# Rounds of six steps instead of four in TensorE's hand-written order, from step 72 on

## The chip, the cores and the metric

The kernel runs on one core of a Trainium2 chip. A core has five engines that run their own instruction streams and meet at semaphores: TensorE (PE, matmuls into PSUM), ScalarE (ACT, exponentials and copies), VectorE (DVE), GpSimd (POOL) and SyncE (SP, which issues DMAs). The metric is device microseconds of one execution, as a median of several. Times in the text are microseconds (us) unless marked ns.

## What is computed

A decoder layer with norms behind each part: chunked self-attention, cross-attention to a context of 1601 rows, and a mixture of experts (8 experts, the best 2 per token weighted, and one shared). There are 4 batches of 256 tokens with 128 channels; attention has 16 heads of 8 channels. Cut to its frame:

```python
x = _layernorm(x + _L0_attn_ref(x, ...))                  # chunks of 128 tokens
x = _layernorm(x + _L0_xattn_ref(x, ctx_1024, ctx_1024, ...))
x = _layernorm(x + _L0_ffn_ref(x, ...))
# cross-attention: softmax(q k / sqrt(8)) v over 1601 context rows, per head
# experts: out = sum_e w_e * swiglu_e(x) + swiglu_shared(x)
# swiglu: h = x @ w1; h * sigmoid(h) * (x @ w2) @ w3
```

## The kernel before

The change concerns the second half of the kernel, in which cross-attention and the experts run interleaved.

**Steps.** Cross-attention goes by batch, by group of 4 heads and by tile of 128 context rows: KT = 13 tiles make a group, STEPS = 52 steps a batch, ALL = 208 steps the whole. Step m has three parts. `cross_scores(m)` (L679) is 4 bf16 matmuls into two PSUM banks, 2*(m%2) and the next, and so waits for the exponential of step m-2. `cross_exp(m)` (L932, ScalarE) turns these two banks into `probs`. `cross_values(m)` (L694) multiplies `probs` by the values, 4 heads side by side in four column groups of PE, into one bank (O_BANK), and adds over the 13 steps of a group; it waits for exp(m). At a group's end ScalarE copies that bank out (`copy_cross_o`, L941), and the next group's first values wait for the copy.

**Jobs.** Other work hangs on step numbers in the table CROSS_JOBS: of each batch the transposes of the attention output (`turn_o`, L597; `turn_n`, L606), its projection (`out`, L614, followed by a residual and the norm, seeded on VectorE and finished on POOL), `turn_y` (L701), the gate (L710) and its exponential. Then come the experts' pieces, one on each of 54 steps from MOE_START on. Each of the 9 experts (the shared one first) has 4 hidden pieces (L723; pieces 1 and 2 fill one bank with x w1, pieces 3 and 4 another with x w2) and 2 output pieces (L734), and an expert's output pieces stand behind the next expert's hidden pieces. Between them ScalarE takes a tanh of the first bank (L898) and VectorE makes two products (L1274, L1280); VectorE adds each output to `xs` (L1290, L1296). In the text, batches are numbered from 0.

**The ring.** All of these jobs share three PSUM banks, taken in turn: a job's `claim` waits until what stood in its bank three claims ago has been copied out.

**The order.** PE's order is written out by hand in rounds of four steps: two scores, the values of the four steps before, two scores, four steps' jobs. If these four steps of values belong to two groups, the round is split: values of the old group, two steps' jobs, values of the new group, two scores, two steps' jobs. ScalarE runs the exponentials of a round in order, the copy of a finished group behind the first pair (`copy_slot`), and the round's jobs behind the fourth. VectorE and POOL run their parts by step number. SyncE loads a group's keys when the scores of three groups before are done. Steps from 208 on hold jobs alone.

Of the kernel before, what the change touches and what calls it, by code (L numbers as in the profile page):

```python
# [17 lines left out]
KT = -(-L // 128)  # L18
# [18 lines left out]
STEPS = G * KT  # L37
ALL = B * STEPS
# [19 lines left out]
ON_SCALAR = 6  # L58


MOE_START = (STEPS + 20, 2 * STEPS + 24, 3 * STEPS + 30, 4 * STEPS + 32)


def cross_jobs():
    jobs = {}

    def add(m, *job):
        jobs.setdefault(m, []).append(job)

    add(1, "turn_n", 1, B - 1)  # L70
    add(3, "out", 1, B - 1)
    for n in range(6, 4 * B):
        if n > 6:
            add((7 * n - 37) // 2, "keys", n)
        add((7 * n - 33) // 2, "values", n)
    for b in range(1, B):
        add(3 + 9 * b, "turn_x", b)
        add(5 + 9 * b, "queries", b)
        add(9 + 9 * b, "bound", b)
    add(40, "gap", 1)  # L80
    add(43, "exact2", 1)
    for b in range(B):
        at = STEPS * (b + 1)
        late = b == B - 1
        add(at + 1, "turn_o", 2, b)
        add(at + 5, "turn_n", 2, b)
        add(at + 8, "out", 2, b)
        add(at + (22 if late else 16), "turn_y", b)
        add(at + (25 if late else 20), "gate", b)
        add(at + (29 if late else 23), "gate_exp", b)  # L90
        m = MOE_START[b]
        for i in range(E + 2):
            if i <= E:
                for piece in range(4):
                    add(m, "hidden", b, i, piece)
                    m += 1
            if i >= 1:
                for piece in range(2):
                    add(m, "expert_out", b, i - 1, piece)
                    m += 1  # L100
    return jobs


CROSS_JOBS = cross_jobs()
LAST = max(CROSS_JOBS) + 1

# [28 lines left out]


def copy_slot(q):
    return 4 * ((KT * q + KT - 1) // 4 + 1)


def build(nc, x, xT, ctxT, w_self, w_cross, b_col, b_row, bv_col, w_moe, gate_w, consts, out):
    ctx = ExitStack()
    with ctx:
# [66 lines left out]
        at = 384  # L210
        hmask_cross, at = cst[:, at:at + H], at + H
        hmask_spot, at = cst[:, at:at + H], at + H
        hmask_inter, at = cst[:, at:at + H], at + H
        iota, at = cst[:, at:at + E], at + E
        blocks, at = cst[:, at:at + 8], at + 8
        minus, at = cst[:, at:at + 8], at + 8
# [256 lines left out]
        def _(pe):  # L473
# [189 lines left out]
            def cross_scores(m):  # L663
                issued[0] = m + 1
                q, k = divmod(m, KT)
                b, g = divmod(q, G)
                s = q % SLOTS
                if k == 0:
                    pe.wait_ge(kst_ready[s], 16 * PARTS * PARTS * (q // SLOTS + 1) + (16 if s else 0))
                if k == 0 and g == 0:  # L670
                    pe.wait_ge(q_stacked[b % 2], 16 * (PARTS * PARTS + PARTS) * (b // 2 + 1))
                if m == 0:
                    pe.wait_ge(k_rows, 1)
                if m < 2:
                    pe.wait_ge(s1_exp, U - 1 + m)
                else:
                    pe.wait_ge(exp_done, m - 1)
                for j in range(HG):
                    last = pe.matmul(ps[0:LK[k], 2 * (m % 2) + j // 2, (j % 2) * S:(j % 2 + 1) * S], kst[0:ROWS, s, j, 128 * k:128 * k + LK[k]], qst[0:ROWS, b % 2, HG * g + j, :], start=True, stop=True)  # L679
                last.then_inc(scored, 1)  # L680
# [46 lines left out]
            def expert_piece(b, i, piece):  # L727
# [7 lines left out]
                if piece == 1:  # L735
                    last.then_inc(filled[PLACE[name][0]], 1)

            pieces = {"keys": keys, "values": values, "means": means, "bv": bias_row, "inter": inter_scores, "turn_o": turn_o, "turn_n": turn_n, "out": project_out,
                      "turn_x": turn_x, "queries": queries, "bound": bound2, "gap": gap2, "turn_y": turn_y, "gate": gate, "gate_exp": lambda b: None,
                      "inter_exp": lambda: None, "norm1": lambda: None, "exact2": exact_maxima2, "hidden": hidden_piece, "expert_out": expert_piece}  # L740
# [18 lines left out]
            def scores_of(*steps):  # L759
                for m in steps:  # L760
                    if m < ALL:
                        cross_scores(m)

            def values_of(steps):
                for m in steps:
                    cross_values(m)

            def jobs_of(*steps):
                for m in steps:
                    for name, *which in CROSS_JOBS.get(m, []):  # L770
                        pieces[name](*which)

            for m in range(0, LAST, 4):
                scores_of(m, m + 1)
                behind = [v for v in range(m - 4, m) if 0 <= v < ALL]
                first_group = behind[0] // KT if behind else 0
                values_of([v for v in behind if v // KT == first_group])
                rest = [v for v in behind if v // KT != first_group]
                if rest:
                    jobs_of(m, m + 1)  # L780
                    values_of(rest)
                    scores_of(m + 2, m + 3)
                    jobs_of(m + 2, m + 3)
                else:
                    scores_of(m + 2, m + 3)
                    jobs_of(m, m + 1, m + 2, m + 3)


        @block.scalar
        def _(sc):  # L790
# [109 lines left out]
            def nothing(*_):  # L900
                pass

            pieces = {"inter_exp": inter_exponent, "exact2": nothing, "norm1": nothing, "keys": keys_out, "values": values_out, "means": means_out, "bv": nothing, "inter": nothing, "turn_o": nothing, "turn_n": turn_n_out, "out": nothing,
                      "turn_x": turn_x_out, "queries": queries_out, "bound": bound_out, "gap": nothing, "turn_y": turn_y_out, "gate": nothing, "gate_exp": gate_exponent,
                      "hidden": tanh_out, "expert_out": nothing}
# [18 lines left out]
            def cross_exp(m):  # L924
                k = m % KT
                sc.wait_ge(scored, m + 1)
                if m < NP:
                    sc.wait_ge(s1_av, U)
                    sc.wait_ge(shift_split, 1)
                else:  # L930
                    sc.wait_ge(av_done, m - NP + 1)
                sc.activation(probs[0:LK[k], m % NP, :], ps[0:LK[k], 2 * (m % 2):2 * (m % 2) + 2, :].rearrange("p b n -> p (b n)"), ACT.Exp, scale=SCALE).then_inc(exp_done, 1)  # L932

            def copy_cross_o(q):
                b, g = divmod(q, G)
                sc.wait_ge(av_done, KT * (q + 1))
                if g == 0:
                    until_filled(sc, (*before("turn_o", 2, b), 1))
                if q == 0:
                    sc.wait_ge(o_copied, TICKS)  # L940
                sc.activation(osb[:, b % 2, g, :], ps[:, O_BANK, 0:S], ACT.Copy).then_inc(o2_copied, 1)  # L941

            for m in range(0, LAST, 4):
                for pair in (m, m + 2):
                    for step in (pair, pair + 1):
                        if step < ALL:
                            cross_exp(step)
                    for q in range(U):
                        if pair == copy_slot(q):
                            copy_cross_o(q)  # L950
                for step in range(m, m + 4):
                    for name, *which in CROSS_JOBS.get(step, []):
                        pieces[name](*which)


        @block.vector
        def _(ve):
# [344 lines left out]
            def nothing(*_):  # L1302
                pass
# [19 lines left out]
        def _(po):  # L1323
# [64 lines left out]
            def nothing(*_):  # L1388
                pass
# [77 lines left out]
```

## Time and profile before

| | |
|---|---|
| median of 3 runs | 431.84 us (430.96 to 432.47) |
| profiled execution | 429.53 us |
| its span, first to last instruction | 427.7 us |
| PE busy | 382.9 us, 90% of the span |
| ScalarE busy | 268.5 us, 63% |
| VectorE busy | 188.7 us, 44% |
| POOL busy | 94.5 us, 22% |

A busy PE is not a PE at its peak: ends of matmuls are modelled, and a row's duration overlaps the next row's start a little. So blocks of PE's timeline are best compared from start to start. The granted clock is PE's clock as a share of its full 2.4 GHz.

### The profile page before, as it was taken

Reading aid. Unit: us, or ns where it says so; the run is one execution under the profiler, and the core shown is the slowest. Engines: PE = TensorE matmul, PEld = TensorE weight load, DVE = VectorE, ACT = ScalarE, POOL = GpSimd, SP = SyncE. Lnnn points to the kernel's source line nnn. Section 1 sums busy time; section 2 is a strip of 40 time slices with the busy share of each in tenths; the row PEclk is TensorE's granted clock in tenths of the full one; section 3 lists DMA queues with packets and bytes.
Section 4 is the critical chain, followed back from the end, with each engine's and each line's share of the span. In section 5 each row is a group of like instructions: output and inputs, shape, how many; then the busy total and the mean of one; then the engine's idle time right before and its main releaser. Section 6 shows DMA issues by size and latency. Waiting matters only on the chain.

```text
span 427.7 us, 9995 instructions
## 1 busy us (share of the span) xinstructions
PE 382.9 (90%) x3950; PEld 265.4 (62%) x3950; DVE 188.7 (44%) x538; ACT 268.5 (63%) x341; POOL 94.5 (22%) x214
## 2 busy tenths in 40 slices
PE   5798797979997788899999999999899999989993
PEld 2686575555563454566677766657676666667792
DVE  2777667557876001041223324222232412257776
ACT  3774454666777777767777777877677787612220
POOL 8939526611230003000000303000030120012300
PEclk9999899999999999999999999999999999999997
DMA  7311753675664989555525534052324000000000
GB/s 245 99 59 59 111 121 89 91 179 176 186 97 99 111 151 130 139 85 84 89 45 73 78 51 77 14 74 48 52 41 62 2 14 2 2 0 2 12 2 12
DMA packets 22711, 32.76 MB, mean 77 GB/s; under 512 B 2712, under 2 KB 15960, under 8 KB 22616
## 3 DMA queue, kind: packets, MB, share of 16 engines
q1 hardware_dynamic: 22256, 31.91, 39.4%
q8 instruction: 32, 0.52, 0.5%
q10 hardware_dynamic: 408, 0.20, 0.3%
q14 instruction: 15, 0.12, 0.1%
HBM read 23.58 MB, written 5.44 MB: 68 GB/s over the span
## 4 chain that ended last, share of the span: by engine, by line
PE 71%; DVE 8%; issue 7%; ACT 7%; DMA 4%; SPq 1%; DVEq 0%; ACTq 0%
PE ps L694 22%; PE ps L679 18%; PE ps L723 12%; PE ps L734 6%; ACT probs L932 5%; DMA kst<-key_parts 3%; PE ps L573 3%; PE ps L521 2%; PE ps L477 1%; PE ps L585 1%; PE ps L513 1%; DVE mid L1274 1%; DMA xsT<-in_xT 1%; ACT mid L898 1%; SPq L366 1%
## 5 line engine op out<-in xcount | busy, mean ns | idle before, releaser
L932 ACT ACTIVATE probs<-ps 128x1024 f32<-128x1024 f32 (+1 forms) x208 | 200.9, 1025 | 75.2 <-PE ps L679 74.7
L679 PE MATMUL ps<-qst,kst 96*128 96x256 bf16 (+1 forms) x832 | 112.1, 274 | 12.0 <-ACT probs L932 10.4
L679 PEld LDWEIGHTS ps<-qst,kst 96*128 96x128 bf16 (+1 forms) x832 | 74.6, 99 | 54.0 <-ACT probs L932 29.6
L694 PE MATMUL ps<-probs,vst 128*9 128x256 f32 (+1 forms) x1664 | 101.8, 380 | 2.3 <-issue 2.1
L723 PE MATMUL ps<-xsT,late 128*128 128x256 f32 x288 | 73.0, 384 | 4.0 <-DVE mid L1274 2.7
L694 PEld LDWEIGHTS ps<-probs,vst 128*9 128x9 f32 (+1 forms) x1664 | 39.7, 90 | 46.6 <-issue 15.9
L313 POOL TENSOR_TENSOR root<-rstd 128x2 f32<-128x2 f32 x30 | 6.5, 218 | 248.5 <-DVE rstd L1139 239.8
L1274 DVE SCALAR_TENSOR_TENSOR mid<-mid,ps 128x512 f32<-128x512 f32 x36 | 24.8, 688 | 78.2 <-ACT mid L898 78.2
L723 PEld LDWEIGHTS ps<-xsT,late 128*128 128x128 f32 x288 | 50.1, 190 | 12.3 <-DVE mid L1274 3.6
L898 ACT ACTIVATE mid<-ps 128x512 f32<-128x512 f32 x36 | 21.6, 600 | 30.9 <-PE ps L723 30.9
L734 PE MATMUL ps<-late,mid 128*128 128x128 f32 x288 | 39.2, 277 | 1.4 <-DVE mid L1280 1.0
L734 PEld LDWEIGHTS ps<-late,mid 128*128 128x128 f32 x288 | 36.6, 191 | 5.0 <-DVE mid L1280 1.8
L1280 DVE SCALAR_TENSOR_TENSOR mid<-mid,ps 128x512 f32<-128x512 f32 x36 | 24.8, 688 | 28.9 <-PE ps L723 27.0
L1296 DVE SCALAR_TENSOR_TENSOR xs<-ps,gw,xs 128x128 f32<-128x128 f32 x64 | 19.4, 345 | 24.5 <-PE ps L734 24.2
L1341 POOL TENSOR_TENSOR late<-late 128x400 bf16<-128x400 f32 (+1 forms) x16 | 15.1, 941 | 44.4 <-DVE late L1071 38.2
L849 ACT ACTIVATE probs<-ps 128x1024 f32<-128x1024 f32 x16 | 15.6, 1021 | 10.4 <-PE ps L573 7.1
L573 PE MATMUL ps<-kst 64*128 64x128 f32 x256 | 17.7, 292 | 2.6 <-DVEq L1036 2.6
L1333 POOL TENSOR_SCALAR kst<-probs,cst 128x256 f32<-128x256 f32 x32 | 19.5, 623 | 1.2 <-ACT probs L798 1.1
L573 PEld LDWEIGHTS ps<-kst 64*128 64x128 f32 x256 | 16.1, 200 | 4.7 <-issue 4.5
L1375 POOL TENSOR_SCALAR xs<-xs,mv,rstd 128x128 f32<-128x128 f32 x20 | 16.2, 819 | 1.1
L513 PE MATMUL ps<-late,wcross 128*128 128x400 f32 (+1 forms) x32 | 13.9, 517 | 0.8 <-DVE late L1061 0.4
L521 PE MATMUL ps<-wcross,late 128*128 128x128 f32 (+1 forms) x104 | 14.6, 279 | 0.0
(155 smaller groups left out, 311.2 us busy)
## 6 DMA issues: line engine op xcount, KB each, us to landing
kst<-key_parts SPq DMA_DIRECT2D x144, 100.1 KB
key_parts<-late SPq DMA_DIRECT2D x12, 300.0 KB, 3.8
late<-in_w_moe SPq DMA_DIRECT2D x9, 384.0 KB, 17.3
late<-in_ctxT SPq DMA_DIRECT2D x4, 800.5 KB, 11.8
qst<-qparts SPq DMA_DIRECT2D x33, 64.0 KB
key_parts<-late SPq DMA_DIRECT2D x4, 300.8 KB, 4.0
kst<-kst SPq DMA_DIRECT2D x2, 300.4 KB
xsT<-in_xT SPq DMA_DIRECT2D x1, 512.0 KB, 3.8
```

The costliest lines, as they stand in the source:

```text
L521: last = pe.matmul(ps[0:LK[t], into, i * D:(i + 1) * D], ctxs[:, b % 2, 128 * t:128 * t + LK[t]], wcross[:, 2, :], start=True, stop=True)
L573: last = pe.matmul(ps[:, 2 * (u % 2) + t, at:at + 128], km[64 * t:64 * t + 64, b % 2, 2 * g + a, c * 128:(c + 1) * 128], qm[64 * t:64 * t ...
L679: last = pe.matmul(ps[0:LK[k], 2 * (m % 2) + j // 2, (j % 2) * S:(j % 2 + 1) * S], kst[0:ROWS, s, j, 128 * k:128 * k + LK[k]], qst[0:ROWS, ...
L694: last = pe.matmul(ps[32 * j:32 * j + VW, O_BANK, 0:S], vst[0:LK[k], b, k, HG * g + j, :], probs[0:LK[k], m % NP, j * S:(j + 1) * S], star ...
L723: last = pe.matmul(ps[:, bank(name), f * S:(f + 1) * S], moe_w[:, e, a * F + f * 128:a * F + (f + 1) * 128], xsT[:, b * S:(b + 1) * S], st ...
L734: last = pe.matmul(ps[:, bank(name), piece * D:(piece + 1) * D], hidden[:, k % 2, f * S + piece * 128:f * S + (piece + 1) * 128], moe_w[:, ...
L898: sc.activation(gated[:, k % 2, :], ps[:, bank(("hidden", b, i, 0)), :], ACT.Tanh, scale=0.5).then_inc(tanh_done, 1)
L932: sc.activation(probs[0:LK[k], m % NP, :], ps[0:LK[k], 2 * (m % 2):2 * (m % 2) + 2, :].rearrange("p b n -> p (b n)"), ACT.Exp, scale=SCALE ...
L1274: ve.scalar_tensor_tensor(gated[:, k % 2, :], gated[:, k % 2, :], 1.0, ps[:, src, :], ALU.add, ALU.mult).then_inc(free, 1)
L1280: ve.scalar_tensor_tensor(hidden[:, k % 2, :], gated[:, k % 2, :], 0.5, ps[:, src, :], ALU.mult, ALU.mult).then_inc(free, 1)
L1296: last = ve.scalar_tensor_tensor(xs[:, t, :], ps[:, src, p * D:(p + 1) * D], gw[:, t, EXPERTS[i]:EXPERTS[i] + 1], xs[:, t, :], ALU.mult, A ...
L1333: last = po.tensor_scalar(km[:, b % 2, i, :], kf1[:, b * S:(b + 1) * S], blocks[:, i:i + 1], minus[:, i:i + 1], ALU.mult, ALU.add)
```

## The change

From step 72 on the rounds have six steps: two scores, the six values of the round before, two scores, the jobs of the first three steps, two scores, the jobs of the last three. Where the values belong to two groups, the first three steps' jobs go between the two parts of the values. Rounds up to step 71 stay as they are. ScalarE runs the first three steps' jobs behind the fourth exponential of a round and the others behind the sixth. Batch 1's experts start at step 132 instead of 128, and the jobs behind a batch's attention count from the first round that starts at or behind the batch's end (108 instead of 104 for batch 1, 210 instead of 208 for batch 3).

```diff
-MOE_START = (STEPS + 20, 2 * STEPS + 24, 3 * STEPS + 30, 4 * STEPS + 32)
+CYCLES = [(m, 4) for m in range(0, 72, 4)] + [(m, 6) for m in range(72, 306, 6)]
+
+
+def cycle_after(v):
+    return min(m for m, _ in CYCLES if m > v)
+
+
+MOE_START = (STEPS + 20, 2 * STEPS + 28, 3 * STEPS + 30, 4 * STEPS + 32)
...
-        at = STEPS * (b + 1)
+        at = cycle_after(STEPS * (b + 1) - 1)
...
 def copy_slot(q):
-    return 4 * ((KT * q + KT - 1) // 4 + 1)
+    return cycle_after(KT * q + KT - 1)
...
-            for m in range(0, LAST, 4):
+            before_it = 0
+            for m, n in CYCLES:
+                if m >= LAST:
+                    break
+                half_way = m + n // 2
                 scores_of(m, m + 1)
-                behind = [v for v in range(m - 4, m) if 0 <= v < ALL]
+                behind = [v for v in range(m - before_it, m) if v < ALL]
                 first_group = behind[0] // KT if behind else 0
                 values_of([v for v in behind if v // KT == first_group])
                 rest = [v for v in behind if v // KT != first_group]
                 if rest:
-                    jobs_of(m, m + 1)
+                    jobs_of(*range(m, half_way))
                     values_of(rest)
-                    scores_of(m + 2, m + 3)
-                    jobs_of(m + 2, m + 3)
-                else:
-                    scores_of(m + 2, m + 3)
-                    jobs_of(m, m + 1, m + 2, m + 3)
-
+                scores_of(m + 2, m + 3)
+                if not rest:
+                    jobs_of(*range(m, half_way))
+                scores_of(*range(m + 4, m + n))
+                jobs_of(*range(half_way, m + n))
+                before_it = n
...
-            for m in range(0, LAST, 4):
-                for pair in (m, m + 2):
+            for m, n in CYCLES:
+                if m >= LAST:
+                    break
+                for pair in range(m, m + n, 2):
...
-                for step in range(m, m + 4):
-                    for name, *which in CROSS_JOBS.get(step, []):
-                        pieces[name](*which)
+                    steps = []
+                    if pair == m + 2:
+                        steps += range(m, m + n // 2)
+                    if pair == m + n - 2:
+                        steps += range(m + n // 2, m + n)
+                    for step in steps:
+                        for name, *which in CROSS_JOBS.get(step, []):
+                            pieces[name](*which)
```

## Rows read from the trace of the kernel before

**Rows 1.** The page's chain that ended last: shares of the span by engine.

```profile
PE 71%; DVE 8%; issue 7%; ACT 7%; DMA 4%; SPq 1%; DVEq 0%; ACTq 0%
```

**Rows 2.** Windows: stretch, length, busy time (instructions) by engine, granted clock, DMA share, GB/s.

```profile
175.30:372.34 197.04, 192.28 (x2020) 130.44 (x2020) 56.01 (x174) 147.22 (x177) 15.98 (x56) 1.00 0.33 52
```

**Rows 3.** PE's waits from 175.3 to 372.3: total us, times, longest.

```profile
PE ps L679 <- ACT probs L932: 3.5, 11, 0.7
```

**Rows 4.** PE's timeline, a whole round: start, duration, line, shapes, count [idle before].

```profile
216.89 1.92 PE L694 MATMUL ps<-probs,vst 128*9 128x256 f32 x32
218.74 1.05 PE L679 MATMUL ps<-qst,kst 96*128 96x256 bf16 x8
219.62 1.89 PE L723 MATMUL ps<-xsT,late 128*128 128x256 f32 x8
221.35 1.04 PE L679 MATMUL ps<-qst,kst 96*128 96x256 bf16 x8
222.32 1.92 PE L694 MATMUL ps<-probs,vst 128*9 128x256 f32 x32
```

**Rows 5.** PE's timeline, the split round at step 92 and the next scores.

```profile
206.61 1.16 PE L734 MATMUL ps<-late,mid 128*128 128x128 f32 x8
207.70 0.62 PE L694 MATMUL ps<-probs,vst 128*9 128x256 f32 x8
208.25 1.05 PE L679 MATMUL ps<-qst,kst 96*128 96x256 bf16 x8
209.13 1.03 PE L723 MATMUL ps<-xsT,late 128*128 128x256 f32 x4
210.00 0.60 PE L679 MATMUL ps<-qst,kst 96*128 96x256 bf16 x4
210.89 0.61 PE L679 MATMUL ps<-qst,kst 96*128 96x256 bf16 x4 [0.29 <-ACT probs L932]
```

**Rows 6.** PE's timeline, scores of steps 66 to 69, no job between.

```profile
167.37 1.05 PE L679 MATMUL ps<-qst,kst 96*128 96x256 bf16 x8
169.09 0.61 PE L679 MATMUL ps<-qst,kst 96*128 96x256 bf16 x4 [0.68 <-ACT probs L932]
170.00 0.61 PE L679 MATMUL ps<-qst,kst 96*128 96x256 bf16 x4 [0.30 <-ACT probs L932]
```

**Rows 7.** PE's timeline: a gate, and waits in the rounds of 180 and 184.

```profile
331.65 0.51 PE L710 MATMUL ps<-gatew,xsT 128*128 128x8 f32 x4
...
338.88 0.61 PE L679 MATMUL ps<-qst,kst 96*128 96x256 bf16 x4 [0.26 <-ACT probs L932]
...
341.03 1.05 PE L694 MATMUL ps<-probs,vst 128*9 128x256 f32 x16 [0.56 <-issue]
```

**Rows 8.** PE's timeline, batch 2's transposes and the piece behind them.

```profile
300.78 1.04 PE L597 MATMUL ps<-cst,osb 128*128 128x128 f32 x8
302.96 1.13 PE L723 MATMUL ps<-xsT,late 128*128 128x256 f32 x4 [1.14 <-DVE mid L1274]
```

**Rows 9.** The page's groups: ScalarE's tanh; busy us, mean ns, idle before.

```profile
L898 ACT ACTIVATE mid<-ps 128x512 f32<-128x512 f32 x36 | 21.6, 600 | 30.9 <-PE ps L723 30.9
```

**Rows 10.** PE's timeline behind step 207: three waits for VectorE.

```profile
376.81 1.13 PE L723 MATMUL ps<-xsT,late 128*128 128x256 f32 x4 [0.62 <-DVE mid L1274]
...
383.86 1.99 PE L723 MATMUL ps<-xsT,late 128*128 128x256 f32 x8 [1.23 <-DVE mid L1280]
...
398.91 1.13 PE L723 MATMUL ps<-xsT,late 128*128 128x256 f32 x4 [0.96 <-DVE mid L1274]
```

**Rows 11.** Granted clock in two windows, columns as in rows 2; PE's timeline around the first.

```profile
50.00:52.00 2.00, 2.00 (x24) 2.00 (x22) 1.80 (x7) 0.84 (x2) 1.16 (x2) 0.53 1.00 107
140.30:175.30 35.00, 29.09 (x345) 16.06 (x345) 2.74 (x13) 25.84 (x31) 3.99 (x14) 1.00 0.91 138
...
41.03 2.06 PE L573 MATMUL ps<-kst 64*128 64x128 f32 x32
49.19 0.44 PE L621 MATMUL ps<-cst,xs 128*128 128x128 f32 x2 [3.19 <-DVE xs L1148]
49.56 3.31 PE L573 MATMUL ps<-kst 64*128 64x128 f32 x32
```

## The prediction

> **What bounds the kernel now.** I read the chain of waits first: TensorE (PE) carries 71% of the span [rows 1]. The change begins at step 72, so I marked in PE's timeline the start of step 72's first score (175.30 us) and of the values of step 204 (372.34 us). Between them PE is busy 192.28 of 197.04 us at full granted clock [rows 2]. PE's waits there show who holds it up in the rest: ScalarE's exponentials, 11 times, 3.5 us in all [rows 3]. So in this stretch PE's own order is the bound, and the change has to pay in fixed costs between blocks or in waits. The span is 427.7 us, the profiled execution took 429.53 us, and the median of the three runs is 431.84 us. I work out a difference in the trace and add it to the median.
>
> **Prices, start to start** (a row's duration runs about 0.16 us into the next row, so I subtract starts). From a full round of four [rows 4]: values of four steps 1.85; two scores after values and ahead of pieces 0.88, so 0.44 each; four hidden pieces 1.73, so 0.43 each; two scores ahead of values 0.97, so 0.09 more than ahead of pieces. From a split round [rows 5]: one step of values 0.55, so a step costs (1.85 - 0.55) / 3 = 0.43 and a block of values 0.12 beside its steps; two pieces ahead of values 1.09, ahead of scores 0.87, so 0.2 for the passage from pieces to values.
>
> What a score waits for: there are four score banks, two to a step, so score m+2 needs exp(m) finished. Two scores, nothing between, and two more scores stand in the rounds of steps 60 to 71 [rows 6]: the third starts 1.72 us after the first and the fourth 2.63, instead of 0.88 and 1.32. ScalarE has nothing else queued there, so this is the bare latency and then the pace of exponentials, 0.91.
>
> **The change part by part.**
>
> 1. *Fewer blocks of values.* The values of steps 68 to 203 take 34 blocks before and 23 after, not counting the second halves of split ones. Each of the 11 saved costs 0.12 + 0.09 = 0.21 [rows 4, 5]: **-2.3 us**. That the blocks of three pieces multiply costs nothing: pieces start at 0.43 whether two or four stand together, and scores behind them cost 0.44 [rows 4, 5].
>
> 2. *Split rounds.* A round whose values cross a group of 13 steps is split, with pieces between the parts to hide ScalarE's copy of the finished group. In the old order two pieces are left between the second pair of scores and the next round; the new round's first score then waits not at all and its second 0.29, start to start 0.89 instead of 0.44, so 0.45 [rows 5]. In the new order all three first pieces go between the parts and the diff then issues scores m+2, m+3, m+4, m+5 with nothing between. That is the pattern of [rows 6]: the pieces behind start at 2.63 + 0.44 = 3.07 instead of 1.76, a loss of 1.31. ScalarE can't have run ahead: it had only two exponentials and a copy to do during the values and pieces. Split rounds are at 80, 92, 120, 132, 144, 172, 184, 196 before and at 96, 108, 120, 132, 144, 174, 186, 198 after, eight each. 8 x (1.31 - 0.45) = **+6.9 us**. Nothing later gives it back, as PE is the bound and the exponentials that it waited for were not early for anything.
>
> 3. *The empty places.* Six steps have no expert piece in either version. Before, they lie in the rounds of 124, 180 and 184, two each; the waits there are 0.26 and 0.56 idle [rows 7], about 1.0 start to start. After, batch 1's pieces start at 132 instead of 128 and round 126 has only the gate (0.51 less the overlap, 0.36 [rows 7]). Scores 128 to 133 then go at ScalarE's pace: 0, 0.44, 1.72, 2.63, 3.54, 4.45, and the values start at 4.99 instead of 0.88 + 0.36 + 0.88 + 0.97 = 3.09. Loss 1.9, minus 1.0, plus the 0.2 that the old split round at 184 saved by having no pieces: **+1.1 us**.
>
> 4. *The turned outputs of batch 2.* Before, the transposes stand between pieces 2 and 3 of one expert; with three ring banks, piece 3 needs the bank of pieces 1 and 2, which goes through ScalarE's tanh and VectorE. 300.78 to 302.96 is 2.18 for a block of 0.96 [rows 8]: 1.2 lost. After, the order is pieces 3 and 4, transposes, output piece, and that needs the bank that VectorE's one 0.69 us operation empties during the transposes. **-1.2 us**, with up to 0.1 new.
>
> 5. *ScalarE's order.* It takes the first three pieces' jobs behind exp(m+3). Only where these hold the first two pieces of a batch's first expert is a tanh (0.60 [rows 9]) put ahead of exp(m+4). In the split rounds 132 and 186 the second score of the next round then waits: about 0.25 each, **+0.5 us**, between 0 and 0.6 each. In the others the tanh stands behind exp(m+5), where six steps of values follow.
>
> 6. *Slack in whole rounds.* Score m+5 reaches PE at 0.88 + 3 x 0.435 + 0.44 = 2.63 and may start at 2.63 [rows 6]; score m+7 the same. I take **0**. The bound below is 0, as nothing can start earlier than PE reaches it; above, 0.1 for both in each of some 20 rounds, +4.
>
> 7. *The tail behind step 207* holds the same pieces and turns in another order. The transposes' wait goes (0.70 start to start, 0.62 idle); the wait of 1.23 behind VectorE's norm moves to the next bank and grows by some 0.6, because the output piece now needs its predecessor's tanh; the gate's weights come behind the last output piece on VectorE, ahead of the product that ends the 0.96 wait, +0.65; smaller ones are worth -0.2 [rows 10]. **+0.3 us**, between -0.9 and +1.2.
>
> 8. *The rest.* SyncE's loads wait for scores of groups 26 steps back and POOL's norms for the residual jobs, which keep their slots (batch 2) or move later together by four (batch 1): covered, and without that cover each would hold PE up at one place per group or batch. Passages that fall out of split rounds give 0.3 back: **-0.3 us**.
>
> Sum: -2.3 + 6.9 + 1.1 - 1.2 + 0.5 + 0 + 0.3 - 0.3 = **+5.0 us**. Profiled that is 434.5, and by the median 431.84 + 5.0 = **436.8 us**.
>
> **The rivals.**
>
> *A, forecast*: as above, 434.5 to 439. Chance 0.75.
>
> *B, faster*: the four scores in a row cost no more than a split round costs now, since ScalarE is idle ahead of them. Then parts 2 and 5 fall away (-7.4) and the fewer blocks and the freed transposes win: 429.4 us. It decides from a stall of under 0.6 us per split round (8 x 0.15 more than now, against 2.4 saved). Against it: [rows 6] shows 1.72 and 2.63 with ScalarE just as idle; a bank can't be refilled before its exponential has run. Chance 0.05.
>
> *C, no change*: the stall is there, but about half as long (some exponentials run early, or smaller savings that I don't see): 431 to 433. Chance 0.07.
>
> *D, slower still*: the exact fit of part 6 misses, by a copy or a tanh that starts exp(m+2) late, and each whole round waits at both its pairs: 436.8 + 4 = 441 us. It decides from 0.05 us of lateness. Against it: an old round with two pieces shows a wait that is the same 0.29 each time [rows 5], so the latency is steady. Chance 0.11.
>
> *E, the clock*: waits of 0.4 to 0.9 us in eight rounds make the chip grant the lower clock. In this trace the clock fell to 0.53 after PE had stood for 3.2 us, and one block of 32 matmuls then took 3.31 instead of 2.06 us, 1.25 lost; the stretch from 140.3 us, with waits like those of [rows 6] round after round, kept 1.00 [rows 11]. Eight falls of 1.25 would give 436.8 + 10 = 447 us. The waits to come are of the size of those that left the clock alone. Chance 0.02. The Trainium skill, page "TensorE: Matmul & The Clock Gate", section "A second HAM failure mode: psum-queue depth-cycling", tells of a kernel in which PE idled briefly and often between groups of matmuls as it cycled through PSUM banks, and whose clock went to and fro between its two levels; by that, rival E would be the forecast. Row 140.3 to 175.3, the same bank cycle with the same short waits, doesn't agree.
>
> **How the numbers follow.** Forecast 436.8 us, the time of A. The range leaves out B, E, the lower part of C and the upper part of D: 433.5 to 440.0. A measurement of this kernel tells about 0.3% (1.3 us) from no change. Slower: A, D, E and a little of C, 0.89; within: most of C, 0.06; faster: B, 0.05.
>
> **What would show it.** Right: PE's timeline has eight places with eight score matmuls, a wait near 0.68, four more, a wait near 0.3, four more, then pieces; PE's waits for ScalarE's exponentials in the stretch grow from 3.5 to some 11 us; a block of six steps of values takes 2.7 us; the wait at the transposes of batch 2 is gone. Wrong: if pairs behind three pieces wait too (D); if blocks of six steps start to start take over 2.8, when part 1 shrinks; if the granted clock in the stretch is under 1.00 (E).

## The result, and the profile after

The median of the changed kernel is 436.47 us (4 runs, 434.02 to 439.78) against 432.15 us before: a ratio of 1.0118, 95% interval 1.0075 to 1.0162. Forecast were 436.8 us and +5.0 on the median of three runs before; measured is +4.3 against four. The profiled execution took 434.02 us, its span 432.2 us against 427.7: +4.5. Runs of one kernel lie several us apart here (see the last section), so the ratios compare the fast runs alone, and those of the experiments go against new runs of the kernel before: 23 with a median of 433.12 us for the first four, 17 with 432.59 us for the last three. The comparisons below are made in the traces, from the first score of step 72 to the values of step 204, and the timed ratios stand beside them.

The window of this stretch in the changed kernel, columns as in rows 2:

```profile
175.28:377.90 202.62, 193.21 (x2024) 131.64 (x2025) 57.07 (x176) 145.57 (x177) 15.94 (x56) 1.00 0.32 51
```

PE's waits there, columns as in rows 3; no other wait is listed:

```profile
PE ps L686 <- ACT probs L943: 10.1, 22, 0.7
```

The stretch is 202.62 us long instead of 197.04 [rows 2]. It holds two pieces more than before, 0.87 us, which the stretch behind it is spared; so it lost 4.7. PE is busy about as long as before, those two pieces aside, and its waits for the exponentials went from 3.5 us in 11 places [rows 3] to 10.1 in 22. The granted clock is 1.00 in both. That the busy time didn't fall by what the fewer blocks save has to do with how ends are modelled: a row in front of a wait is counted to its full end, while elsewhere some 0.17 of it lies under the next row (scores at 213.07 below run 1.05 us, while pairs without a wait take 0.88). Eleven waits more make some 1.9 us of that.

PE's timeline, a whole round (step 84's), a split round (step 96's) and the empty round (step 126's); the columns are those of rows 4:

```profile
192.45 2.78 PE L701 MATMUL ps<-probs,vst 128*9 128x256 f32 x48
195.16 1.05 PE L686 MATMUL ps<-qst,kst 96*128 96x256 bf16 x8
196.05 1.03 PE L730 MATMUL ps<-xsT,late 128*128 128x256 f32 x4
196.91 0.61 PE L741 MATMUL ps<-late,mid 128*128 128x128 f32 x4
197.36 1.06 PE L686 MATMUL ps<-qst,kst 96*128 96x256 bf16 x8
198.25 0.61 PE L741 MATMUL ps<-late,mid 128*128 128x128 f32 x4
...
210.79 2.35 PE L701 MATMUL ps<-probs,vst 128*9 128x256 f32 x40
213.07 1.05 PE L686 MATMUL ps<-qst,kst 96*128 96x256 bf16 x8
214.79 0.61 PE L686 MATMUL ps<-qst,kst 96*128 96x256 bf16 x4 [0.68 <-ACT probs L943]
215.71 0.61 PE L686 MATMUL ps<-qst,kst 96*128 96x256 bf16 x4 [0.31 <-ACT probs L943]
216.15 0.61 PE L741 MATMUL ps<-late,mid 128*128 128x128 f32 x4
...
258.75 1.05 PE L686 MATMUL ps<-qst,kst 96*128 96x256 bf16 x8
...
260.56 0.60 PE L686 MATMUL ps<-qst,kst 96*128 96x256 bf16 x4 [0.42 <-ACT probs L943]
261.38 0.61 PE L686 MATMUL ps<-qst,kst 96*128 96x256 bf16 x4 [0.22 <-ACT probs L943]
262.29 0.61 PE L686 MATMUL ps<-qst,kst 96*128 96x256 bf16 x4 [0.30 <-ACT probs L943]
263.20 0.61 PE L686 MATMUL ps<-qst,kst 96*128 96x256 bf16 x4 [0.30 <-ACT probs L943]
263.74 1.92 PE L701 MATMUL ps<-probs,vst 128*9 128x256 f32 x32
```

In the whole round nothing waits: six values take 2.71 from start to start, pairs of scores 0.88 to 0.89, also between two blocks of three pieces. In the split round the four scores start at 0, 1.72 and 2.64 and the pieces at 3.08, the pattern of [rows 6]; there are eight such places. In the empty round six scores go at ScalarE's pace and the values start 4.99 behind the first.

### The profile page after: what moved, and what is told of

Same layout as the page of the kernel before. It is cut to its first block and busy times, and to the rows that moved or that the text cites. A ratio compares the mean times of both kernels' runs of the same rounds, so it can differ in the third digit from the quotient of the medians.

```text
span 432.2 us, 9995 instructions
## 1 busy us (share of the span) xinstructions
PE 382.8 (89%) x3950; PEld 265.3 (61%) x3950; DVE 189.4 (44%) x538; ACT 266.8 (62%) x341; POOL 94.6 (22%) x214
## 5 line engine op out<-in xcount | busy, mean ns | idle before, releaser
L686 PEld LDWEIGHTS ps<-qst,kst 96*128 96x128 bf16 (+1 forms) x832 | 73.7, 99 | 60.0 <-ACT probs L943 28.5
L701 PE MATMUL ps<-probs,vst 128*9 128x256 f32 (+1 forms) x1664 | 99.8, 380 | 1.6 <-issue 1.6
L701 PEld LDWEIGHTS ps<-probs,vst 128*9 128x9 f32 (+1 forms) x1664 | 40.7, 90 | 45.2 <-issue 11.8
L741 PE MATMUL ps<-late,mid 128*128 128x128 f32 x288 | 41.2, 276 | 1.0 <-DVE mid L1298 0.5
L741 PEld LDWEIGHTS ps<-late,mid 128*128 128x128 f32 x288 | 38.4, 191 | 3.7 <-DVE mid L1298 1.1
```

Source lines behind the costliest of these rows:

```text
L701: last = pe.matmul(ps[32 * j:32 * j + VW, O_BANK, 0:S], vst[0:LK[k], b, k, HG * g + j, :], probs[0:LK[k], m % NP, j * S:(j + 1) * S], star ...
L741: last = pe.matmul(ps[:, bank(name), piece * D:(piece + 1) * D], hidden[:, k % 2, f * S + piece * 128:f * S + (piece + 1) * 128], moe_w[:, ...
```

## The experiments

The stretches of all traces in one table, us. The rounds of six hold 0.87 of pieces more in it than the rounds of four.

| kernel | step 72's first score | values of step 204 | stretch | against |
|---|---|---|---|---|
| before | 175.30 | 372.34 | 197.04 | |
| changed | 175.28 | 377.90 | 202.62 | before: +5.58, +4.7 for equal pieces |
| new values behind the second pair | 176.40 | 370.90 | 194.50 | changed: -8.12 |
| jobs two, two, two | 177.44 | 375.21 | 197.77 | changed: -4.85 |
| rounds of four, new values behind | 176.99 | 371.46 | 194.47 | before: -2.57 |
| values three and three | 174.19 | 378.83 | 204.64 | changed: +2.02 |
| experts from 128 | 175.88 | 380.62 | 204.74 | changed: +2.12 |
| rounds of four, transposes later | 177.95 | 374.51 | 196.56 | before: -0.48 |
| mended | 178.32 | 370.63 | 192.31 | changed: -10.31 |

**New group's values behind the second pair.** The decisive run: the four scores in a row are taken apart, by moving the new group's values; no work is added or taken out.

```diff
-                if rest:
+                if rest and n == 4:
                     jobs_of(*range(m, half_way))
                     values_of(rest)
                 scores_of(m + 2, m + 3)
-                if not rest:
+                if not rest or n == 6:
                     jobs_of(*range(m, half_way))
+                if rest and n == 6:
+                    values_of(rest)
                 scores_of(*range(m + 4, m + n))
```

> The changed kernel, with one thing moved: in the eight split rounds of six the new group's values stand behind the second pair of scores and the first three pieces, so that four scores never stand in a row. Theory (the four scores in a row cost 1.31 us per split round): a wait of up to 0.7 stays where the old group has one step (rounds 96 and 174) and 0.24 where it has two (108 and 186), so 8 x 1.31 - 1.8 = 8.7 us less than the changed kernel: span about 423.5, some 4 us under the kernel before. Rival (ScalarE's exponentials are the bound of these rounds, and the wait turns up at the next pair): span 430 to 432, PE's waits for exponentials still near 10 us.

Measured: median 428.02 us, ratio to before 0.9882 (0.9828 to 0.9935), span 425.2. PE's timeline of the split rounds at steps 96 and 120 in this kernel:

```profile
209.81 0.62 PE L701 MATMUL ps<-probs,vst 65*9 65x256 f32 x8
210.67 0.61 PE L686 MATMUL ps<-qst,kst 96*128 96x256 bf16 x4 [0.24 <-ACT probs L945]
211.59 0.61 PE L686 MATMUL ps<-qst,kst 96*128 96x256 bf16 x4 [0.31 <-ACT probs L945]
212.04 1.03 PE L730 MATMUL ps<-xsT,late 128*128 128x256 f32 x4
...
245.50 1.48 PE L701 MATMUL ps<-probs,vst 128*9 128x256 f32 x24
246.92 1.05 PE L686 MATMUL ps<-qst,kst 96*128 96x256 bf16 x8
247.80 1.03 PE L730 MATMUL ps<-xsT,late 128*128 128x256 f32 x4
```

Where the old group has one step short waits stay, where it has two one of about 0.2; where it has three there is none. The stretch lost 8.12 us, and about 1.2 more would have gone had the clock not dipped once in it (last section): 9.3, forecast 8.7. PE's waits for the exponentials in the stretch are 3.3 us in 10 places, so the wait doesn't turn up elsewhere. So the pace of ScalarE's exponentials does not bound these rounds; the order of the four scores does.

**Jobs two, two, two.** Another way to take the four scores apart.

```diff
-                if rest:
-                    jobs_of(*range(m, half_way))
+                if rest and n == 6:
+                    jobs_of(m, m + 1)
                     values_of(rest)
...
+                    scores_of(m + 2, m + 3)
+                    jobs_of(m + 2, m + 3)
+                    scores_of(m + 4, m + 5)
+                    jobs_of(m + 4, m + 5)
...
```

> The changed kernel, with the six steps' jobs of a split round as two between the values, two behind the second pair and two behind the third. Theory: only score m+5 waits, 0.45 start to start, instead of 1.31; the pair behind the third block arrives at 4.38 and may start at 4.35. So 8 x 0.86 = 6.9 us less than the changed kernel: span about 425.3. Rival (the wait goes on to the next pair): 8 x 0.4 = 3.3 less, span about 429.

Measured: median 431.53 us, ratio 0.9985 (0.9940 to 1.0030), span 429.5; the stretch 4.85 us shorter, between the two forecasts. PE's timeline of the round at step 96, and behind it ScalarE's copy of the finished group:

```profile
211.40 1.13 PE L730 MATMUL ps<-xsT,late 128*128 128x256 f32 x4
212.95 2.35 PE L701 MATMUL ps<-probs,vst 128*9 128x256 f32 x40 [0.42 <-issue]
215.23 1.05 PE L686 MATMUL ps<-qst,kst 96*128 96x256 bf16 x8
216.11 1.06 PE L741 MATMUL ps<-late,mid 128*128 128x128 f32 x8
217.01 0.60 PE L686 MATMUL ps<-qst,kst 96*128 96x256 bf16 x4
217.87 0.61 PE L686 MATMUL ps<-qst,kst 96*128 96x256 bf16 x4 [0.26 <-ACT probs L951]
...
212.42 0.43 ACT L960 ACTIVATE osb<-ps 128x256 f32<-128x256 f32 x1
```

In six of the eight rounds the scores behave as expected: one waits, 0.26 to 0.29. In the rounds of 132 and 186 the pair behind waits too, 0.31, as the rival had it. And I had left out the cover of ScalarE's copy of the finished group: it runs behind a tanh and two exponentials, to 212.85, and with one old step and two pieces in front of them the new values start at 212.95, after a wait of 0.42. Two such waits lie in the stretch, 0.9 us in all. Both together are most of the 2.0 us that are missing from the theory's 6.9. Three pieces between the parts, as in the change, hide the copy; no wait for it is listed there.

**Rounds of four, new values behind.** The same mend in the kernel before, to see what the length of the rounds is worth.

```diff
-                if rest:
+                if rest and m >= 72:
+                    scores_of(m + 2, m + 3)
+                    jobs_of(m, m + 1)
+                    values_of(rest)
+                    jobs_of(m + 2, m + 3)
+                elif rest:
                     jobs_of(m, m + 1)
                     values_of(rest)
```

> The kernel before, rounds of four, with the split rounds from step 72 on ordered as in the run above: second pair of scores and two steps' jobs between the two parts of the values. Theory: the waits of 0.45 in eight split rounds and of 0.63 at one block of values turn into 0.67 in two rounds and 0.24 in three: some 2.1 us less than before, span about 425.6; and the rounds of six with the same split stay 2 us under it, by their 11 blocks of values fewer (2.3) and the transposes (1.2) minus the empty round (1.1). Rival (the length of rounds is of no account once the split is mended): both the same within 0.5 us.

Measured: median 431.47 us, ratio 0.9950 (0.9905 to 0.9995); the stretch 2.57 us shorter than before (forecast 2.1). Against rounds of six with the same mend, for equal pieces: 194.47 against 194.50 - 0.87 = 193.6, and 192.4 without that trace's dip. The last run below, whose stretch has no dip, gives the same 192.4 when its one further gain in the stretch (0.97) is put back: 192.31 + 0.97 - 0.87. So with the split mended in both, longer rounds are 2.1 us ahead (0.8 with the dip left in), as against 4.7 behind in the change as it was made. The rival is out. These 2.1 hold the fewer blocks, batch 2's transposes and the empty round together.

**Values three and three.** The reverse of the change's gain: more blocks of values.

```diff
-                values_of([v for v in behind if v // KT == first_group])
+                late_three = behind[3:] if len(behind) == 6 and (behind[-1] + 1) // KT == first_group else []
+                values_of([v for v in behind if v // KT == first_group and v not in late_three])
...
                 if not rest:
                     jobs_of(*range(m, half_way))
+                    values_of(late_three)
```

> The changed kernel, with the six values of twelve whole rounds cut in two: three behind the first pair, three behind the first three jobs. No score waits for more than before. Theory (a block of values has a fixed cost, 0.12, and 0.2 from pieces to values): eleven rounds lose 0.32 each, 3.5 us, and the empty round 126 gains about 1, as values stand where nothing stood: span about 434.7. Rival (a block's fixed cost is an artefact of modelled ends): span 431 to 432.

Measured: median 437.40 us, ratio 1.0110 (1.0040 to 1.0180); the stretch is 2.02 us longer than the changed kernel's, forecast 2.5. Two misses lie behind that number. The empty round gained 0.4 and not 1: from its first pair to the next round's values it takes 8.30 (254.86 to 263.16) instead of 8.67, as the scores behind its second block still wait, 0.68 and 0.30. The other eleven rounds lost the remaining 2.4, 0.22 each and not 0.32. So a block of values has a fixed cost that isn't an artefact, and the passage from an output piece to values is cheaper than the 0.2 of [rows 5]:

```profile
375.38 0.61 PE L741 MATMUL ps<-late,mid 128*128 128x128 f32 x4
375.91 1.48 PE L701 MATMUL ps<-probs,vst 128*9 128x256 f32 x24
377.33 0.71 PE L741 MATMUL ps<-late,mid 128*128 128x128 f32 x4
```

0.53 from piece to values, where the piece in front of scores takes 0.45: 0.08. Three values take 1.42, as 0.12 + 3 x 0.43 gives. In [rows 5] the pieces stand between two blocks of values, and behind a block of values a piece takes 0.54 (377.33 to 377.87), 0.09 more: that 0.2 held two passages.

**Experts from 128.** The change's shift of batch 1's experts undone.

```diff
-MOE_START = (STEPS + 20, 2 * STEPS + 28, 3 * STEPS + 30, 4 * STEPS + 32)
+MOE_START = (STEPS + 20, 2 * STEPS + 24, 3 * STEPS + 30, 4 * STEPS + 32)
```

> The changed kernel, with batch 1's experts from step 128 instead of 132. Theory: round 126 no longer stands empty (1.9 us less), the empty places lie at 182 to 185 and cost some 1.4 there; and as the pieces' places shift by two, the first two pieces of each of batch 1's experts fall into the first three jobs in some rounds, so that ScalarE takes their tanh ahead of exp(m+4) and the pair behind waits some 0.15, up to nine times: 1.4. Sum +0.9: span about 433.1. Rival (the place of the tanh in ScalarE's order costs nothing): -0.5, span about 431.7, and no wait of pairs outside split and empty rounds.

Measured: median 436.95 us, ratio 1.0127 (1.0049 to 1.0206); the stretch 2.12 us longer than the changed kernel's, forecast 0.9. The empty places at 182 to 185 cost 1.4 as expected: four scores start 0.86, 0.92 and 0.91 apart and the values 3.23 behind the first instead of 0.88 + 0.97. Round 126 gives only 1.4 back, not 1.9: 5.35 with four pieces of 0.43 in it (259.35 to 264.70) against 4.99. The tanh hardly counts: three pairs ahead of values take 1.09, 1.09 and 1.05 instead of 0.97, where up to nine times 0.15 was expected. What I had not seen coming is a wait of an output piece (0.33, about 0.5 start to start) and this one:

```profile
305.19 1.04 PE L604 MATMUL ps<-cst,osb 128*128 128x128 f32 x8
307.37 0.70 PE L730 MATMUL ps<-xsT,late 128*128 128x256 f32 x2 [1.14 <-DVE mid L1292]
```

With the pieces' places shifted by two, batch 2's transposes fall once more between pieces 2 and 3 of an expert, and the wait of [rows 8] is back, 1.2 us. So the changed kernel is rid of it by the shift of its experts to step 132.

**Rounds of four, transposes later.** That wait by itself, in the kernel before.

```diff
-        add(at + 1, "turn_o", 2, b)
+        add(at + (3 if b == 2 else 1), "turn_o", 2, b)
```

> The kernel before, rounds of four, with batch 2's transposes two steps later, behind all four hidden pieces of an expert. Theory: the wait of 1.14 at the piece behind the transposes goes, nothing else changes: 1.2 us less, span about 426.5. Rival (the wait moves to the output piece, whose bank the second product empties): up to 0.9 of it comes back behind the transposes, span about 427.4.

Measured: the stretch 0.48 us shorter; median 431.19 us, ratio 0.9996 (0.9953 to 1.0040), in which a difference of this size can't be seen. Neither expectation held:

```profile
304.29 0.60 PE L597 MATMUL ps<-cst,osb 128*128 128x128 f32 x4
305.61 0.66 PE L597 MATMUL ps<-cst,osb 128*128 128x128 f32 x4 [0.72 <-DVE mid L1274]
```

The transposes take two banks themselves, and the second is the one that the tanh and the first product still hold. With the four pieces back to back, only two come between. In the changed kernel a whole block of values lies between pieces 2 and 3, so the same order costs nothing there.

**Mended.** The first run's kernel with two more edits: values between the scores of the empty round, and batch 3's gate weights two steps earlier.

```diff
+                bare = m == MOE_START[1] - 6
+                first = [v for v in behind if v // KT == first_group]
-                values_of([v for v in behind if v // KT == first_group])
+                values_of(first[:2] if bare else first)
...
+                if bare:
+                    values_of(first[2:4])
                 scores_of(*range(m + 4, m + n))
+                if bare:
+                    values_of(first[4:])
...
-        add(at + (29 if late else 23), "gate_exp", b)
+        add(at + (27 if late else 23), "gate_exp", b)
```

> The first run's kernel (rounds of six, new group's values behind the second pair and three jobs), with two more edits: in the empty round 126 the six values stand in three pairs between the pairs of scores, and batch 3's gate weights stand two steps earlier, ahead of the last output piece on VectorE. Theory: round 126 loses 0.8 instead of 1.9, and the wait of 1.66 at batch 3's second expert gets 0.65 shorter, so 1.7 us less than the first run; by its own profile without its two short stretches of lower clock (about 2.3 us) that one would be at 422.9, so span about 421.2, some 1.5% under the kernel before. Rival (the last products wait for something else): the tail keeps its 1.66, span about 421.9.

Measured: median 427.29 us, ratio 0.9889 (0.9836 to 0.9942): faster than both kernels, and not to be told from the first run's. The stretch is 192.31 us. From the first pair of the empty round to the values behind the next pair it takes 254.97 to 262.67, 7.70, where the changed kernel takes 255.07 to 263.74, 8.67: 0.97 gained, forecast 1.1. The second edit brought nothing. PE's timeline at batch 3's first pieces in this kernel:

```profile
391.71 1.89 PE L730 MATMUL ps<-xsT,late 128*128 128x256 f32 x8
394.09 1.13 PE L730 MATMUL ps<-xsT,late 128*128 128x256 f32 x4 [0.49 <-DVE xs L1322]
396.19 1.13 PE L730 MATMUL ps<-xsT,late 128*128 128x256 f32 x4 [0.96 <-DVE mid L1300]
```

From the first piece of batch 3 to the one that waits for the first product it takes 4.48 us, in the changed kernel 4.41 (398.99 to 403.40, below). VectorE does the same work without a pause in either order, the gate's weights (1.4 us) among it: from the first product of batch 2's last expert to that of batch 3's first one 6.86 us here (388.58 to 395.44) and 6.83 in the changed kernel (395.84 to 402.67). That run of VectorE is the bound here.

## Why the prediction was right, and where it was off

By its own parts:

1. *Fewer blocks of values, -2.3.* Six values take 2.71, as 0.12 + 6 x 0.43 gives; pairs between pieces cost 0.88. The three-and-three run puts the fixed cost back and loses 0.22 a block, where the price here was 0.21. Held.
2. *Split rounds, +6.9.* Scores at 0, 1.72, 2.64, pieces at 3.08: 3.07 was forecast. PE's waits for the exponentials grew by 6.6 us in all, these rounds and the empty one together. Taking the four scores apart, with no work taken out, gives 8.1 to 9.3 us back. This is the cause, shown both ways.
3. *The empty places, +1.1.* 4.99 from the first score to the values, as forecast; mended, 0.97 comes back. With pieces in the round (experts from 128) 1.4 of the 1.9 come back.
4. *Batch 2's transposes, -1.2.* In the changed kernel the block of 0.96 takes 1.04: the wait is gone, and 0.08 of the 0.1 allowed is there. With the pieces shifted by two it returns. My reason was only half of it, as the rounds of four show, where the same order moves most of the wait to the transposes. PE's timeline of the changed kernel:

```profile
303.98 1.04 PE L604 MATMUL ps<-cst,osb 128*128 128x128 f32 x8
305.02 0.68 PE L741 MATMUL ps<-late,mid 128*128 128x128 f32 x4
```

5. *ScalarE's order, +0.5.* In the rounds behind 132 and 186 the pair ahead of the values takes 1.12 instead of 0.97 (272.45 to 273.57 and 352.68 to 353.80 in PE's timeline): 0.15 each, so 0.3.
6. *Slack, 0.* Pairs behind three pieces show no wait; rival D is out.
7. *The tail, +0.3.* This term missed, by 0.5. From the values of step 204 to the last output piece the kernel before takes 47.45 us (372.34 to 419.79), the changed one 46.39 (377.90 to 424.29); less the 0.87 of two pieces it is 0.2 faster. PE's timeline of the changed kernel there:

```profile
385.32 0.68 PE L741 MATMUL ps<-late,mid 128*128 128x128 f32 x4 [0.49 <-DVE mid L1292]
...
389.01 1.13 PE L730 MATMUL ps<-xsT,late 128*128 128x256 f32 x4 [1.24 <-DVE xs L1314]
...
398.99 2.76 PE L730 MATMUL ps<-xsT,late 128*128 128x256 f32 x12
403.40 1.13 PE L730 MATMUL ps<-xsT,late 128*128 128x256 f32 x4 [1.66 <-DVE mid L1292]
```

   The transposes' wait is gone, and the wait behind the norm moved one bank on, 1.24 instead of the 1.23 of [rows 10]; with the 0.49 ahead of it, which was 0.27 before, that is some 0.2 more where I had 0.6. The last wait grew from 0.96 to 1.66, as forecast, but not for the reason given: in the kernel before, the gate's weights already stood ahead of the product that ends it. VectorE's timeline there, the last of the weights and that product:

```profile
395.85 0.17 DVE L1267 TENSOR_TENSOR gw<-gw 128x16 f32<-128x16 f32 x1
...
398.17 0.69 DVE L1274 SCALAR_TENSOR_TENSOR mid<-mid,ps 128x512 f32<-128x512 f32 x1
```

   There too VectorE works without a pause from the first product of batch 2's last expert to this one, 6.42 us (391.75 to 398.17) against 6.83 in the changed kernel. So this bound got 0.4 longer, not 0.65. The rest of the longer wait costs nothing: PE only reaches batch 3's first piece sooner behind the first of these products, 3.15 (395.84 to 398.99) instead of 3.41 (391.75 to 395.16).
8. *The rest, -0.3*, was a lump for passages; it has no run of its own.

The stretch was forecast at +4.7 and lost 4.7, so what the tail missed is about the whole gap between the forecast of +5.0 and the span's +4.5. That the stretch fits so well is partly luck: the tanh cost 0.2 less than its term, and no run isolates what made that up or what stands in the lump of part 8. That the timed median comes within 0.3 us of the forecast is luck too, with the changed kernel's runs up to 6 us apart.

The rivals: B (the stall costs no more than now) falls with the timeline of the split rounds, C with the same eight places, each of which shows the full waits of 0.68 and 0.3, and with the size of the result, D with the whole rounds. E did not decide the comparison, as the granted clock of the stretch is 1.00, but dips of the clock behind short waits exist, as the last section shows.

## What to carry to other kernels

Where one engine runs a hand-written order with two buffers between it and a second engine, count the work between any score and the one that reuses its buffer, above all in the rounds that leave the pattern: longer rounds gained about 2 us here once the split was mended, and eight irregular rounds in which four scores met cost some 7. A block that is already there (part of the values) can serve as the cover, and then the longer round wins. Moving a piece of work along the queue of the engine that bounds a stretch changed nothing here, as it stayed ahead of the product that was waited for.

## What the runs showed of the hardware that was not expected

Rival E was priced by rows in which short waits left the clock alone. Later traces show that they don't always. In the first run's kernel the empty round's waits are the same as in the changed kernel, but there the clock fell. A window of that run, columns as in rows 2; in the changed kernel the same window shows 1.00:

```profile
260.00:264.00 4.00, 3.72 (x28) 1.57 (x32) 1.29 (x8) 3.21 (x5) 0.46 (x1) 0.57 0.51 77
```

Its PE timeline at the same place:

```profile
259.37 0.61 PE L686 MATMUL ps<-qst,kst 96*128 96x256 bf16 x4 [0.22 <-ACT probs L945]
260.28 1.95 PE L686 MATMUL ps<-qst,kst 96*128 96x256 bf16 x8 [0.30 <-ACT probs L945]
262.16 2.69 PE L701 MATMUL ps<-probs,vst 128*9 128x256 f32 x32
264.78 1.05 PE L686 MATMUL ps<-qst,kst 96*128 96x256 bf16 x8
```

Two scores and four values took 4.50 us from start to start; the same blocks behind the same waits take 3.30 in the changed kernel (262.29 to 265.59): 1.2 lost to one dip. Dips of this depth, some 4 us long, lie in all nine traces, at changing places and most of them ahead of the stretch: at 48 to 56 us in six traces (before and changed among them, in the kernel before behind the 3.2 us wait of [rows 11]), at 76 to 80 in three, at 90 to 96 in three. The granted clock is 0.62 at 172 to 176 us in the first run's trace, in code that all kernels share, and 1.00 there in the kernel before. That some runs of one kernel lie several us from others goes with their mean granted clock: the changed kernel's four runs took 434.02, 435.69, 437.24 and 439.78 us at 0.993, 0.992, 0.984 and 0.977. In the runs of the first experiment and of the mended kernel the two don't go together (426.03 us at 0.983 and 428.63 at 0.987 in the first), so the clock is not all of it.

So far the trace agrees with the rule behind rival E, from the Trainium skill, page "TensorE: Matmul & The Clock Gate", section "A second HAM failure mode: psum-queue depth-cycling" (brief, frequent idling of PE makes its clock go to and fro): this dip came right behind three waits of PE (0.42, 0.22 and 0.30). But most rounds with such waits kept the full clock, so that the rule as the forecast, 447 us, would have been wrong by some 10 us. What decides when a dip comes was not tried.
